# A two-layer convolution kernel: one of two shifted copies moved to DMA, loads and two inverse transforms moved in the order

### What does this kernel compute?

```python
# layer 0
v = gn(x)
dh, dw = difference to the next row / column (0 at the edge)
diff = einsum('bchw,oc->bohw', concat([v, dh, dw], 1), conv_w) + conv_b
xf = rfft2(v)                       # 32 modes kept at both ends of H, 32 of W
out_ft[:, :, :32, :32]  = einsum('bixy,ioxy->boxy', xf[:, :, :32, :32],  w1)
out_ft[:, :, -32:, :32] = einsum('bixy,ioxy->boxy', xf[:, :, -32:, :32], w2)
x = x + diff + irfft2(out_ft)
# layer 1
x = x + conv3x3(gn(x), weight, padding=1) + bias
```

### What was edited?

For layer 0, the first of the copies from `win` to `mid` becomes a DMA from SyncE, of 32 partitions in place of 64 (the weights of the other 32 are zero there); VectorE keeps the others. TensorE waits for it by a semaphore for each slot. Loads 0 and 1 of the next image go out in layer 0, and no longer, for the image after, between the stores of layer 1; loads 2 to 5 stay between stores; load 6 moves to the start of the next body, beside load 7. Of the four inverse transforms, two come on TensorE between the next image's three chunks and layer 1, and two in layer 1, after chunks 4 and 9.

```diff
--- before.py
+++ after.py
@@ -65,7 +65,8 @@
 NP = 3
 IP = 4
 EC = 4
-INV = (2, 5, 8, 11)
+INV = (-1, -1, 4, 9)
+INV_HI = (1, 2, 7, 12)
 
 
 
@@ -739,6 +740,7 @@
         h_out = [sem("hn_out0"), sem("hn_out1")]
         hi_out = sem("win_hi")
         lo_out = sem("win_lo")
+        mid_in = [sem(f"mid_in{i}") for i in range(RING)]
         below0 = sem("below0")
         skewed = [sem("skewed0"), sem("skewed1")]
         edged = sem("edged1")
@@ -789,12 +791,17 @@
                 c = k - 16 if k < EC else 2 * k - 7
             return 32 * b + c, c % 2
 
+        def shifts(k):
+
+            g0 = GC * (k % RING)
+            i = 1 if k == 0 else 0
+            return [(mid[0][0:32, :, g0 + i:g0 + GC, :], win[0][0:32, :, g0 + i:g0 + GC, :])]
+
         def skews(a, k):
 
             slot = k % RING
             g0 = GC * slot
-            i = 1 if a == k == 0 else 0
-            r = [(mid[a][0:64, :, g0 + i:g0 + GC, :], win[a][0:64, :, g0 + i:g0 + GC, :])]
+            r = [(mid[1][0:64, :, g0:g0 + GC, :], win[1][0:64, :, g0:g0 + GC, :])] if a else []
             if slot < RING - 1:
                 r.append((mid[a][64:128, :, g0 + 1:g0 + GC + 1, :], win[a][64:128, :, g0:g0 + GC, :]))
             else:
@@ -820,9 +827,9 @@
             def load(b, par, m):
 
                 if m < 2:
+
                     wait(sp, xe_in[m], 64 * b)
                     step_over()
-                    wait(sp, o_st[m], 64 * (4 * (b - 2) + 1))
                 else:
                     wait(sp, x_in[m % 2], 64 * (3 * b + (m - 2) // 2))
                     step_over()
@@ -836,30 +843,50 @@
                     sp.dma_start(rows(out, b, m)[r], place(par, 2 * m, 2, slice(32 * r, 32 * r + 32))
                                  ).then_inc(o_st[m % 2], 16)
 
+            def shift(b, k):
+                wait(sp, conv[0], 2 * NC * b + 2 * (k - RING + 1))
+                step_over()
+                sp.wait_ge(lo_out, made(0, b, k)[0] + 1)
+                for dst, src in shifts(k):
+                    sp.dma_start(dst, src).then_inc(mid_in[k % RING], 16)
+
             def body(b, par, more, inverts):
 
-                load(b, par, NC // 2 - 1)
+                for m in (6, 7):
+                    load(b, par, m)
+                shift(b, 7)
+                if more:
+                    for m in range(2):
+                        load(b + 1, 1 - par, m)
+                shift(b, 8)
                 if inverts:
                     sp.wait_ge(inv_ps, IP * (b + 2))
                     load_modes(sp, b + 2)
-                sp.wait_ge(skewed[0], NC * b + NC)
+                for k in range(9, NC):
+                    shift(b, k)
+                sp.wait_ge(conv[0], 2 * NC * b + 2 * (NC - RING) + 1)
 
                 sp.dma_start(mid[0][0:32, :, 0:1, :], win[0][96:128, :, GR - 1:GR, :]).then_inc(below0, 16)
+                if more:
+                    for k in range(EC):
+                        shift(b + 1, k)
                 for m in range(NC // 2):
                     store(b, par, m)
-                    if inverts and m in (1, 2):
-                        load(b + 2, par, m - 1)
-                    if more and m > 2:
+                    if more and 3 <= m < 7:
                         load(b + 1, 1 - par, m - 1)
+                    if more and m >= 5:
+                        shift(b + 1, m - 1)
 
             load(0, 0, 2)
             load(0, 0, 3)
+            shift(0, 0)
+            shift(0, 1)
             sp.wait_ge(inv_ps, IP)
             load_modes(sp, 1)
-            for m in range(4, 7):
-                load(0, 0, m)
-            for m in range(2):
-                load(1, 1, m)
+            load(0, 0, 4)
+            load(0, 0, 5)
+            for k in range(2, 7):
+                shift(0, k)
             turns(sp, body)
             for i in range(2):
                 sp.wait_ge(o_st[i], 64 * 4 * B)
@@ -943,8 +970,8 @@
                 act.wait_ge(norm_out, b + 1)
                 for k in range(NC):
                     produce(1, b, k, par)
-                    if inverts and k - 3 in INV:
-                        invert(b + 2, INV.index(k - 3), par)
+                    if inverts and k in INV_HI:
+                        invert(b + 2, INV_HI.index(k), par)
                     if more and 12 <= k < 15:
                         produce(0, b + 1, k - 8, 1 - par)
 
@@ -1057,6 +1084,8 @@
                     if more and k + 1 < EC - 1:
                         evacuate(0, b + 1, k + 1, 1 - par)
                     skew(1, b, k)
+                    if inverts and k:
+                        invert(b + 2, k - 1, par)
                 for k in range(NC):
                     evacuate(1, b, k, par)
                     if k + RING - 1 == NC - 1:
@@ -1101,6 +1130,8 @@
 
                 if k < NC:
                     pe.wait_ge(skewed[a], NC * b + k + 1)
+                if a == 0 and k < NC:
+                    pe.wait_ge(mid_in[k % RING], 16 * (NC // RING * b + k // RING + 1))
                 if a == 1 and k in (0, NC):
                     pe.wait_ge(edged, 2 * b + k // NC + 1)
                 elif k == NC:
@@ -1184,11 +1215,15 @@
                     layer0(b, p, par)
                 for p in range(2 * EC - 2 if more else 0):
                     layer0(b + 1, p, 1 - par)
-                    if p in (1, 2):
-                        mean(b, p - 1)
+                    if p == 1:
+                        mean(b, 0)
+                        mean(b, 1)
                 if not more:
                     for i in range(2):
                         mean(b, i)
+                if inverts:
+                    invert(b + 2, 0)
+                    invert(b + 2, 1)
                 for p in range(2 * NC):
                     layer1(b, p)
                     if inverts and p % 2 and p // 2 in INV:
```

### What did one profiled run look like?

One profiled execution on the slowest core, in us unless ns is written; L12 is line 12 of the kernel. 1 busy time (PEld: TensorE's weight loads), 2 busy tenths in 40 slices (PEclk: granted clock), 3 DMA queues, 4 the chain that ended last, 5 costly groups with the idle time before them and its releaser, 6 DMA issues.

```text
span 3535.5 us, 100423 instructions
## 1 busy us (share of the span) xinstructions
PE 2824.3 (80%) x40520; PEld 1775.0 (50%) x40520; DVE 2897.7 (82%) x5744; ACT 2132.8 (60%) x2593; POOL 1652.0 (47%) x648
## 2 busy tenths in 40 slices
PE   3767767743338999898898999889889989899897
PEld 3766666642213545545454554545455454545545
DVE  7999999945459788988889798887979888888875
ACT  5888888858726555555455555545555554555544
POOL 4777777730044444444444444434444443444533
PEclk9777677775569999999999999999999999999998
DMA  6666666636571728355372826436282644628154
GB/s 197 203 201 203 197 199 200 208 62 129 119 128 29 161 51 186 71 129 119 81 168 44 187 66 134 112 89 151 61 187 52 148 109 92 137 63 192 42 128 97
DMA packets 491724, 453.34 MB, mean 128 GB/s; under 512 B 45141, under 2 KB 488917, under 8 KB 491222
## 3 DMA queue, kind: packets, MB, share of 16 engines
q1 hardware_dynamic: 491222, 446.36, 52.8%
HBM read 294.73 MB, written 142.61 MB: 124 GB/s over the span
## 4 chain that ended last, share of the span: by engine, by line
issue 30%; POOL 23%; PE 8%; DVE 7%; ACT 1%; DMA 1%; SPq 0%; POOLq 0%; ACTq 0%; DVEq 0%
POOL im_win L873 23%; PE ps L1156 5%; DVE im_mid L1000 3%; DVE im_x L985 1%; DVE im_bs L992 1%; PE ps L1137 1%; PE ps L1129 1%; PE ps L1121 1%; DMA im_x<-in_x_dram 1%; PE ps L1172 0%; DVE im_gi L971 0%; ACT im_win L917 0%; DVE im_xe L985 0%; POOLq L872 0%; ACT im_hn L914 0%
## 5 line engine op out<-in xcount | busy, mean ns | idle before, releaser
L873 POOL TENSOR_TENSOR im_win<-im_hn,im_win 128x1024 f16<-128x1024 f32 (+1 forms) x512 | 1101.6, 2154 | 1405.5 <-ACT im_win L917 1396.9
L1156 PE MATMUL ps<-im_mid,im_lw 128*32 128x512 f16 x9792 | 1092.6, 382 | 175.1 <-DVE im_mid L1000 140.3
L1000 DVE COPY im_mid<-im_win 64x2080 f16<-64x2080 f16 (+2 forms) x1152 | 935.9, 822 | 195.9 <-POOL im_win L873 187.8
L1156 PE MATMUL ps<-im_win,im_lw 128*32 128x512 f16 x9216 | 1085.3, 396 | 0.0
L1156 PEld LDWEIGHTS ps<-im_mid,im_lw 128*32 128x32 f16 x9792 | 667.5, 99 | 585.6 <-DVE im_mid L1000 170.4
L258 POOL TENSOR_TENSOR sp_lo<-sp_xt,sp_hi 128x2048 f16<-128x2048 f32 x128 | 522.1, 4079 | 225.6 <-DVE sp_hi L411 187.6
L917 ACT CAST im_win<-im_hn 128x1024 f16<-128x1024 f32 (+1 forms) x512 | 536.9, 1049 | 16.2
L908 ACT ACTIVATE im_hn<-im_x,im_scc 128x1024 f32<-128x1024 f32 x192 | 238.7, 1243 | 500.3 <-PE ps L1137 360.1
L985 DVE SCALAR_TENSOR_TENSOR im_x<-ps,im_q,im_x 128x1024 f32<-128x1024 f32 x384 | 492.7, 1283 | 54.7 <-PE ps L1156 43.5
L1156 PEld LDWEIGHTS ps<-im_win,im_lw 128*32 128x32 f16 x9216 | 467.2, 100 | 3.3
L1137 PE MATMUL ps<-im_win,im_lw 128*64 128x512 f16 x1536 | 436.8, 393 | 9.1 <-DVE im_mid L1000 9.1
(11 more groups left out here) (128 smaller groups left out, 3663.5 us busy)
## 6 DMA issues: line engine op xcount, KB each, us to landing
sp_xt<-in_x_dram SPq DMA_DIRECT2D x128, 1024.0 KB, 5.9
im_x<-in_x_dram SPq DMA_DIRECT2D x384, 256.0 KB, 5.2
out_dram<-im_x SPq DMA_DIRECT2D x384, 256.0 KB, 4.5
im_xe<-in_x_dram SPq DMA_DIRECT2D x128, 256.0 KB, 5.3
out_dram<-im_xe SPq DMA_DIRECT2D x128, 256.0 KB, 3.9
modes<-sp_xi SPq DMA_DIRECT2D x256, 32.0 KB, 4.2
modes_scratch<-mx_g SPq DMA_DIRECT2D x16, 512.0 KB, 8.4
im_gm<-modes_scratch SPq DMA_DIRECT2D x32, 256.0 KB, 6.4
```

Source lines behind the costliest of these rows:

```text
L873: nc.gpsimd.tensor_tensor(win[a][:, 1, g0:g0 + GC, X0:X0 + W + 1 - a], hn[h][:, :, 0:W + 1 - a], win[a][:, 0, g0:g0 + GC, X0:X0 + W + 1 - ...
L1000: last = nc.vector.tensor_copy(to, of)
L1156: last = nc.tensor.matmul(ps[32 * j:32 * j + 32, bank, W * at:W * (at + count)], lw1[:, wl, j, dx, :], rhs, start=(dx == wl == xl == at == 0),
```

### How long did it take before?

| what | value |
|---|---|
| profiled execution | 3537.35 us, span 3535.5 us |
| busy TensorE, VectorE, ScalarE, GpSimd | 80%, 82%, 60%, 47% of the span |
| one chunk of layer 0 in the steady state (2178.94 to 2182.88 us) | 3.94 us on VectorE, without idle time |
| DMA of 32.5 KB, `mid` from `win` (the one of the kernel before) | 1.9 us from issue to landing |
| DMA of 256 KB, x into `x1` | 5.2 us from issue to landing, median |

### What was predicted before the run?

TensorE was taken to bound the image stage, VectorE close behind. A gain of 6 us less 5 us of copy waits left 1 us an image, 16 us over 16 images: 3522 us, range 3445 to 3600 us.

### What happened to the run time?

New time over old: 1.0648, so slower.

The changed kernel takes 3766.86 us (median of 4 runs, 3764.7 to 3771.73) against 3539.96 us in the same comparison: ratio 1.0648, 95% interval 1.0628 to 1.0668. It is 227 us slower.

What follows compares the result with a forecast made beforehand.

Steps and rivals of the forecast that it cites:

- the size of the wait behind the loads: First layer: chunk 7's DMA copy costs TensorE 2 to 3 us, chunk 8's up to 4; 5 us an image on average.
- the hiding: First layer: in every second image TensorE itself comes late from the loop's jump, which hides half the copy wait.
- strongest way to slower: First layer: copies of chunks 5 to 8 all land late behind stores and loads, 9 us an image, giving 3587 us.
- The gain of 6 us an image: Image stage: 6 us an image gained from earlier statistics and two transforms filling the gap before the second layer.
- 2.4 us for the earlier statistics: End of first layer: VectorE, relieved of copies, reaches the statistics about 2.4 us earlier.
- 1.9 us for each of two transforms: Before the second layer: two inverse transforms, 1.9 us each on TensorE, fill a gap of up to 5.1 us.
- less 2 us and up to 2 us: Transform halves among second layer's first chunks cost about 2 us; the load wait before chunk 13 grows by up to 2.
- 15 us of its work: VectorE, image stage: the change takes 16 copies of 0.95 us, some 15 us an image, off it.

### Why was the prediction wrong?

Forecast was 3522 us, 1 us an image gained; measured were 3766.86 us, 14 us an image lost.

**The main cause.** Two of the first layer's copies an image, those of chunks 7 and 8, are issued by SyncE right after 2 MB of loads each and reach TensorE 10 to 11 us after their issue, where one with a free queue lands in about 2.5 us. TensorE waited 184.9 us for such copies over the run, and behind each long wait its matmuls ran at the lower clock (0.61 against 0.38 us). With both copies of a chunk back on VectorE and nothing else undone, the kernel took 3612.65 us, 154 us less. With the copies by DMA in GpSimd's queue and SyncE's loads in their order, it took 3636.0 us, 131 us less, and the waits were 76.3 us. With the same transfers in an order that puts the copies ahead of the loads, it took 3589.15 us, 178 us less, and the waits were 50.8 us; that order also brings the modes forward (below), so not all of the 178 us belong to the copies. In the last image, where no loads of a next image stand ahead of the copy of chunk 8, one wait of 5.9 us is left and the first layer's body takes 55.6 us (47.2 before).

**The step that failed: the size of the wait behind the loads.** The prediction named this very mechanism, and reckoned a landing some 3 us after the last load had been issued: 2 to 3 us of wait for chunk 7, up to 4 for chunk 8, half of it hidden in every second image, 5 us in all. It took the end of SyncE's issuing for the end of the transfers. The waits measured 11.6 us an image, and with the slow matmuls behind them the first layer's body became 14 us longer. SyncE issued 2 MB in 4.2 us in one image; at the 206 to 207 GB/s that the two windows with the wait for chunk 7 show, 2 MB need some 10 us. The trace before already had the number: the modes, issued behind the same two loads, landed 8.1 us after their issue, not 3 (timeline, then the same two transfers by their line in the kernel):

```profile
2170.16 1.48 SPq L728 DMA_DIRECT2D im_gm<-modes_scratch  x2
...
DMA to landing us min/median/max: 8.1/8.1/8.1
```

Little is left of the hiding: TensorE came late from the loop's jump in 5 of 15 images, and there the body took 63.0 us, against 64.6 in the others without the last. The prediction's strongest way to slower had the copies of chunks 5 to 8 all late, 9 us an image; from the second image to the last but one, the long waits were for two copies only, and these waits were longer.

The Trainium skill, "DMA: Bandwidth & Descriptors", section "Queues, rings and completion order", says that each DMA engine takes descriptors in the order of their ring and goes round the queues packet by packet. The traces fit both, with 10.3 us behind 2 MB in one queue and waits of 76.3 instead of 184.9 us with the copies in GpSimd's queue; the turn by packets itself is shown by no run.

**What the prediction did not see: the modes.** The same loads now also stand ahead of the transfer of the modes, for which VectorE waits after chunk 8 of the first layer. With all copies on VectorE and nothing else undone, the kernel still took 3612.65 us; with the modes ahead of the loads as well, 3552.98 us. The cost in the changed kernel itself isn't known: VectorE shows no wait for the modes there, being held up already by TensorE, which waits for the copies.

**The gain of 6 us an image did not come.** From the aggregation of the statistics to the last result of the second layer an image takes 96.5 us after, 96.2 before. The prediction's own terms (2.4 us for the earlier statistics, 1.9 us for each of two transforms, less 2 us and up to 2 us) add up to 2.2 to 4.2 us, so that 6 was already too much. "Gap" below is the time from that aggregation to the first result of the second layer.

- VectorE, relieved of 16 copies an image (15 us of its work by the forecast), should have come 2.4 us earlier to the statistics. The 0.95 us a copy that this goes by was the mean of both layers' copies (and VectorE's work before was 133 us an image, 531.4 us in four, not 135). Its busy time fell by 12.6 us over the whole run, 0.8 us an image: in the first layer's steady state its chunk still took 3.94 us, as the copy that is left falls under GpSimd's subtraction and takes 1.27 us in place of the 0.70 us that each of the two took. With the transforms moved in both kernels, the copies by DMA shortened the gap by 1.5 us (25.6 to 24.1) and, with copies and modes ahead of the loads, by 1.4 us (25.3 to 23.9; the loads of these two kernels are ordered a little differently).
- The two transforms in the gap should have taken work of 1.9 us each out of the second layer. Putting them back in the changed kernel cost that layer 0.3 us and shortened the gap by 3.1 us; the kernel became 20 us faster. With the copies ahead of the loads, putting them back cost 0.1 us and gave 2.7 us, 27 us over the run. TensorE's waits for VectorE's copies at the start of the second layer and in it are 158.5 us with the move, 131.9 without, so that two transforms fewer there became wait. In the gap ScalarE's and VectorE's halves of the transforms stand between the first copies, which start the second layer. The prediction saw this cost, 2 us, but reckoned the move as a net gain; it was a net loss of 2.6 to 2.8 us.

**What was right.** The copies stood behind bulk loads, and chunks 7 and 8 paid for it. The loop's jump costs TensorE the same as before (from the second layer's last result to the first layer's chunk 3 it is 5.8 us on average, 5.9 before), and copies with nothing ahead of them land in 2.2 to 2.5 us.

**What stays open.** With the copies first, the first layer still takes 3 us an image more than before; whether that is the latency of a copy by DMA or the 1 MB that may still be ahead of it was not separated. The diff also moves TensorE's two matmuls for the statistics closer together. With all copies on VectorE and the modes ahead of the loads, TensorE's waits for the statistics are 62.9 us, against 42.1 before; what that move alone costs no run tells.

### What carries over to other kernels?

Before a small transfer that an engine waits for is put into a queue with bulk loads, add up the bytes ahead of it and divide by the rate that the windows show, or read the landing of something that already stands behind such loads; the end of the issuing says nothing of the end of the transfers. A load that moves forward in such a queue delays whatever is behind it, also transfers that the change doesn't touch, so put the urgent ones first and the loads with slack into their gaps. And work moved into a gap is only free if the engines that finish it (here ScalarE and VectorE) are free there too.

### What was unexpected of the hardware?

Here a copy of VectorE that meets a subtraction of GpSimd ends only after that one has ended. The timelines of the changed kernel, VectorE and then GpSimd:

```profile
2312.41 1.20 DVE L1027 COPY im_mid<-im_win 64x2080 f16<-64x2080 f16 x1
2313.65 1.28 DVE L1012 SCALAR_TENSOR_TENSOR im_x<-ps,im_q,im_x 128x1024 f32<-128x1024 f32 x1
2314.97 1.29 DVE L1019 BATCH_NORM_STATS2 im_bs<-im_x 128x6 f32<-128x512 f32 x2
2316.28 1.27 DVE L1027 COPY im_mid<-im_win 64x2080 f16<-64x2080 f16 x1
2317.59 1.29 DVE L1012 SCALAR_TENSOR_TENSOR im_x<-ps,im_q,im_x 128x1024 f32<-128x1024 f32 x1
```

```profile
2310.98 2.08 POOL L900 TENSOR_TENSOR im_win<-im_hn,im_win 128x1028 f16<-128x1028 f32 x1 [1.48 <-ACT im_win L944]
2314.92 2.08 POOL L900 TENSOR_TENSOR im_win<-im_hn,im_win 128x1028 f16<-128x1028 f32 x1 [1.86 <-ACT im_win L944]
```

The copy starts at 2316.28, the subtraction ends at 2314.92 + 2.08 = 2317.00, and the copy ends 0.55 us after that; the copy at 2312.41 likewise ends 0.55 us after the subtraction at 2310.98. Before the change the two copies of a chunk started behind the subtraction and took 1.39 us together (VectorE, then GpSimd):

```profile
2181.46 1.39 DVE L1000 COPY im_mid<-im_win 64x2080 f16<-64x2080 f16 x2
```

```profile
2179.32 2.07 POOL L873 TENSOR_TENSOR im_win<-im_hn,im_win 128x1028 f16<-128x1028 f32 x1 [1.86 <-ACT im_win L917]
```

So half of the copying was taken away and VectorE's chunk stayed at 1.28 + 1.29 + 1.27 us and the small gaps between, 3.94 us. Over the whole run a copy took 1025 ns on average, 822 before. The Trainium skill, "SBUF — State Buffer", section "Who interferes with whom", says that VectorE's two-port copies and GpSimd share a pair of ports, which the first to issue holds for its whole instruction. These rows agree, with both copies ending 0.55 us after the subtraction; that the copies run in such a mode no row tells.
